# Fewer, wider output products in the first attention, a reordered dense block and an earlier start of the second mixture's units

## What was changed

Three stages change. In the first attention the output product takes `Wo` as the stationary operand and both blocks of a pair as 256 moving columns, every second step; its result stands turned, so after each pair ScalarE copies it to `yT`, TensorE turns it back, and VectorE adds it at the start of a step. In the dense block TensorE's order is turn(0), up(0), turn(1), down(0), up(1), down(1), each block is turned as soon as it is normalised, and the norm multiplies by gamma before `rstd` is there and fuses the last two operations. In the second mixture the positions stand in the bank `cb[1]`, so that their products come before the first plain fp32 output; unit 1 has a plain output too, without hi and lo values; and hidden products 2 and 3 come one behind the other.

```diff
@@ -343,6 +343,7 @@
             total = sb("total", [P, 4, NG])
             r = sb("r", [P, 4, NG])
             oT = sb("oT", [P, 2, 8, P])
+            yT = sb("yT", [P, PT2])
             raw = [sb(f"raw{j}", [P, 3 * P]) for j in range(2)]
             one = sb("one", [P, 1])
             k_hi, k_lo = (sb(n, [P, B * NKV], F32R) for n in ("k_hi", "k_lo"))
@@ -354,7 +355,7 @@
             yb = ps("y", (P, 4, P))
             names = ("x_hi_out", "x_lo_out", "w_hi_out", "w_lo_out", "w_hi_late", "w_lo_late", "fill_done", "fill_out",
                      "scores_done", "biased", "max_done", "exp_done", "sum_done", "recip_done", "normed", "turn_done",
-                     "turned_out", "pv_done", "oT_out", "y_done", "x_out", "bo_added", "k_split", "blk_hi_done",
+                     "turned_out", "pv_done", "oT_out", "y_done", "yT_out", "y_turned", "x_out", "bo_added", "k_split", "blk_hi_done",
                      "blk_lo_done", "blk_hi_stored", "blk_lo_stored", "ld", "cast", "one_set", "landed0", "landed1",
                      "cv_done", "cv_out")
             S = {n: sem(n) for n in names}
@@ -433,7 +434,7 @@
 
                 for what in range(3):
                     fill(0, what)
-                for n in range(G + OUT):
+                for n in range(G + OUT + 1):
                     f, b = divmod(n, 2)
                     if n < G:
                         pe.wait_ge(S["fill_out"], 3 * f + 2)
@@ -476,17 +477,22 @@
                                            start=True, stop=True)
                             if h >= 2:
                                 mm.then_inc(S["pv_done"], 1)
+                    t = n - OUT - 1
+                    if 0 <= t < G and t % 8 == 7:
+                        pe.wait_ge(S["yT_out"], t // 8 + 1)
+                        for k in range(2):
+                            mm = pe.transpose(yb[:, 2 + k, :], yT[:, P * k:P * k + P], ident)
+                        mm.then_inc(S["y_turned"], 1)
                     t = n - OUT
-                    if 0 <= t < G:
-                        i, hg, b = t // 8, (t // 2) % 4, t % 2
-                        if t == 0:
+                    if 0 <= t < G and t % 2 == 1:
+                        i, hg = t // 8, (t // 2) % 4
+                        if t == 1:
                             pe.wait_ge(ld_rest, 16 * REST_LOADS)
                         pe.wait_ge(S["oT_out"], t + 1)
                         if hg == 0 and i >= 1:
                             pe.wait_ge(S["x_out"], i)
                         for c in (2 * hg, 2 * hg + 1):
-                            mm = pe.matmul(yb[:, b, :], oT[:, b, c, :], wo[:, c, :], start=(c == 0 and b == 0),
-                                           stop=(c == 7 and b == 1))
+                            mm = pe.matmul(yb[:, 0:2, :], wo[:, c, :], oT[:, :, c, :], start=(c == 0), stop=(c == 7))
                         mm.then_inc(S["y_done"], 1)
 
             @block.scalar
@@ -527,7 +533,12 @@
                 for what in range(3):
                     fill_out(0, what)
                 rows_high(1, PAIRS - 1)
-                for n in range(G + VALUE):
+                for n in range(G + OUT + 1):
+                    t = n - OUT - 1
+                    if 0 <= t < G and t % 8 == 7:
+                        act.wait_ge(S["y_done"], 4 * (t // 8) + 4)
+                        act.activation(yT[:, :], yb[:, 0:2, :].rearrange("p b d -> p (b d)"),
+                                       ACT.Copy).then_inc(S["yT_out"], 1)
                     t = n - TURN
                     if 0 <= t < G:
                         act.wait_ge(S["turn_done"], t + 1)
@@ -564,7 +575,14 @@
                         dve.wait_ge(S["w_hi_out"], 3 * hg + what + 1)
                         dve.tensor_tensor(part(w_lo, what, hg), raw_part(what, hg),
                                           part(w_hi, what, hg).bitcast(F32), ALU.subtract).then_inc(S["w_lo_out"], 1)
-                for n in range(G + OUT + 1):
+                for n in range(G + OUT + 2):
+                    t = n - OUT - 2
+                    if 0 <= t < G and t % 8 == 7:
+                        i = t // 8
+                        dve.wait_ge(S["y_turned"], i + 1)
+                        dve.wait_ge(S["bo_added"], 1)
+                        xp = x_all[:, 2 * i:2 * i + 2, :]
+                        dve.tensor_tensor(xp, yb[:, 2:4, :], xp, ALU.add).then_inc(S["x_out"], 1)
                     if n < G:
                         hg = (n // 2) % 4
                         dve.wait_ge(S["scores_done"], 2 * n + 2)
@@ -589,16 +607,9 @@
                     if 0 <= t < G:
                         dve.wait_ge(S["pv_done"], 2 * t + 2)
                         if t >= 8:
-                            dve.wait_ge(S["y_done"], t - 7)
+                            dve.wait_ge(S["y_done"], t // 2 - 3)
                         hg, b = (t // 2) % 4, t % 2
                         dve.tensor_copy(oT[:, b, 2 * hg:2 * hg + 2, :], ob[:, 0:2, :]).then_inc(S["oT_out"], 1)
-                    t = n - OUT - 1
-                    if 0 <= t < G and t % 8 == 7:
-                        i = t // 8
-                        dve.wait_ge(S["y_done"], t + 1)
-                        dve.wait_ge(S["bo_added"], 1)
-                        xp = x_all[:, 2 * i:2 * i + 2, :]
-                        dve.tensor_tensor(xp, yb[:, 0:2, :], xp, ALU.add).then_inc(S["x_out"], 1)
                     if n == 0:
                         rows_low(1, PAIRS - 1)
 
@@ -1397,7 +1408,7 @@
             names = ("vm_set", "v_all_done", "v_all_out", "qk_done", "qk_out", "q_ready", "v_done", "v_out", "kb_done", "scores_done",
                      "max_done", "shifted", "exp_done", "turn_done", "turned_out", "pv_done", "recip_done", "normed",
                      "oT_done", "oT_out", "y_done", "step", "var_ready", "rstd_ready", "h_ready", "hT_done", "hT_out",
-                     "up_done", "relu_done", "down_done", "pick_landed", "pick_cast")
+                     "up_done", "relu_done", "down_done", "x_ready", "pick_landed", "pick_cast")
             S = {n: sem(n) for n in names}
             pick_f = top.enter_context(nc.sbuf_tensor("b1_pick_f", [CKV, E0 * P], F32))
             block = st.enter_context(nc.Block())
@@ -1486,24 +1497,34 @@
                     pe.matmul(sbk[2 + b // HB][:, P * (b % HB):P * (b % HB) + P], oT[:, P * b:P * b + P],
                               wout[:, :], start=True, stop=True).then_inc(S["y_done"], 1)
 
-                for h in range(2):
-                    pe.wait_ge(S["h_ready"], h + 1)
+                def turn(h):
                     for b in range(HB * h, HB * h + HB):
+                        pe.wait_ge(S["h_ready"], b + 1)
                         mm = pe.transpose(tb[h][:, b % HB, :], hh[:, b, :], ident)
                     mm.then_inc(S["hT_done"], 1)
+
+                def up(h):
                     pe.wait_ge(S["hT_out"], h + 1)
                     for f in range(NF):
                         if h == 1:
                             pe.wait_ge(S["relu_done"], f + 1)
                         pe.matmul(sbk[f][:, :], w1[:, P * f:P * f + P], hT[:, HT * h:HT * h + HT],
                                   start=True, stop=True).then_inc(S["up_done"], 1)
-                for h in range(2):
+
+                def down(h):
                     for b in range(HB * h, HB * h + HB):
                         for f in range(NF):
                             pe.wait_ge(S["relu_done"], NF * h + f + 1)
                             mm = pe.matmul(pv[h][:, P * (b % HB):P * (b % HB) + P], rl[:, f, P * b:P * b + P], w2[:, f, :],
                                            start=(f == 0), stop=(f == NF - 1))
                     mm.then_inc(S["down_done"], 1)
+
+                turn(0)
+                up(0)
+                turn(1)
+                down(0)
+                up(1)
+                down(1)
 
             @block.scalar
             def _(act):
@@ -1639,17 +1660,19 @@
                 def halves(ap):
                     return [ap[:, HB * h:HB * h + HB, :] for h in range(2)]
 
-                def norm(k, h):
+                def norm(k, h, dst, add, done):
 
                     of_half = range(HB * h, HB * h + HB)
                     own_values(*[dve.bn_stats(st6[:, b, :], y[:, b, :]) for b in of_half])
                     own_values(*[dve.bn_aggr(mv[:, b, :], st6[:, b, :]) for b in of_half])
                     dve.tensor_scalar(var[:, HB * h:HB * h + HB], mv[:, HB * h:HB * h + HB, 1], LN_EPS, None,
                                       ALU.add).then_inc(S["var_ready"], 1)
+                    own_values(*[dve.scalar_tensor_tensor(out=y[:, b, :], in0=y[:, b, :], scalar=mv[:, b, 0:1], in1=gamma,
+                                                          op0=ALU.subtract, op1=ALU.mult) for b in of_half])
                     dve.wait_ge(S["rstd_ready"], k + 1)
-                    own_values(*[dve.tensor_scalar(y[:, b, :], y[:, b, :], mv[:, b, 0:1], rstd[:, b:b + 1],
```

(77 more changed lines are left out.)

## What the kernel has to compute

```python
x = x + L0_attn(layernorm(x))       # 16 heads of 64, relative bias; out @ Wo + bo
x = x + L0_xattn(...); x = x + L0_ffn(...)
x = x + L1_attn(layernorm(x))       # strided attention, then the dense block:
    h = layer_norm(x + attn_out, gamma, beta)
    return layer_norm(h + relu(h @ W1 + b1) @ W2 + b2, gamma, beta)
x = x + L1_xattn(...)
x = x + L1_ffn(layernorm(x))        # 8 experts, 2 for each row:
    logits = xt @ Wg; gates = softmax(logits)
    # idx1, idx2: best and second best; pos1, pos2: running counts per expert, kept if < C
    h = gelu(xe @ W1 + b1); ye = h @ W2 + b2
    out = ye[idx1, pos1] * (w1 * keep1) + ye[idx2, pos2] * (w2 * keep2)
```

## Baseline

| what | value |
|---|---|
| time, median of 3 runs | 582.07 us (581.82 to 584.65) |
| the profiled execution's own time | 586.07 us |
| its span | 584.3 us |
| TensorE matmul busy | 482.6 us (83%) |
| VectorE, ScalarE, GpSimd busy | 372.1, 335.4, 264.1 us |

### One profiled run, no edit

How to read it: one execution, slowest core, us unless ns; L and a number is a source line. 1 busy time by engine, 2 the same in 40 slices (tenths; PEclk the granted TensorE clock), 3 DMA queues, 4 the chain that set the end, 5 groups by cost and what they waited for, 6 DMA issues and landing times. The chain is left out here.

```text
span 584.3 us, 10052 instructions
## 1 busy us (share of the span) xinstructions
PE 482.6 (83%) x3221; PEld 370.9 (63%) x3221; DVE 372.1 (64%) x906; ACT 335.4 (57%) x659; POOL 264.1 (45%) x294
## 2 busy tenths in 40 slices
PE   4699999998688858899986995927678687999996
PEld 2578787876466636688853674524456474777774
DVE  4777777764737635466654676377437467788875
ACT  3787676765447745355543452404447465888883
POOL 1799687767335640566643900012001471354410
PEclk9799999999759976999995998877779957999999
DMA  6605332333264000544414000002660001121101
GB/s 190 210 24 151 94 101 84 92 89 101 75 145 121 1 2 2 156 134 130 123 38 121 1 1 0 1 14 69 169 163 1 2 1 37 37 59 51 36 0 36
DMA packets 34689, 41.81 MB, mean 72 GB/s; under 512 B 5178, under 2 KB 26612, under 8 KB 34420
## 3 DMA queue, kind: packets, MB, share of 16 engines
q1 hardware_dynamic: 33796, 40.65, 25.2%
q10 hardware_dynamic: 848, 0.60, 0.4%
HBM read 30.70 MB, written 8.18 MB: 67 GB/s over the span
## 5 line engine op out<-in xcount | busy, mean ns | idle before, releaser
L1251 POOL TENSOR_TENSOR e_gc<-e_g,e_c 128x512 f32<-128x512 f32 x32 | 42.0, 1313 | 42.3 <-ACT e_g L1234 22.4
L1995 DVE TENSOR_TENSOR e_h_lo<-e_h,e_h_hi 128x512 fp32r<-128x512 f32 x60 | 51.0, 881 | 15.1 <-ACT e_h_hi L1856 15.0
L944 ACT ACTIVATE x_pT<-x_turn 77x1024 f32<-77x1024 f32 x32 | 32.6, 1020 | 33.4 <-PE x_turn L890 33.4
L1852 ACT ACTIVATE e_h<-e_h,m_b 128x512 f32<-128x512 f32 x64 | 43.5, 686 | 11.0 <-PE e_h L1754 10.9
L546 ACT ACTIVATE a_p<-xn_all,a_least 128x128 f32<-128x128 f32 x128 | 40.7, 390 | 6.1 <-DVE a_least L578 6.0
L890 PE MATMUL x_turn<-consts,x_p 128*77 128x128 f32 x256 | 40.1, 306 | 4.5 <-ACT x_p L949 4.5
L692 POOL TENSOR_TENSOR a_p<-a_p,a_r 128x512 f32<-128x512 f32 x32 | 33.3, 1040 | 20.1 <-DVE a_r L587 20.1
L890 PEld LDWEIGHTS x_turn<-consts,x_p 128*77 128x77 f32 x256 | 32.0, 165 | 14.2 <-ACT x_p L949 12.1
L1210 ACT ACTIVATE e_h_hi<-e_h 128x512 fp32r<-128x512 f32 x34 | 21.5, 632 | 33.8 <-DVE e_h L1293 28.2
L1299 DVE TENSOR_TENSOR e_h_lo<-e_h,e_h_hi 128x512 fp32r<-128x512 f32 x34 | 23.8, 699 | 26.3 <-ACT e_h_hi L1210 26.3
L575 DVE TENSOR_TENSOR xn_all<-a_score,w_bias 128x256 f32<-128x256 f32 x64 | 24.1, 419 | 23.0 <-PE a_score L445 23.0
(11 more groups left out here) (302 smaller groups left out, 1471.2 us busy)
## 6 DMA issues: line engine op xcount, KB each, us to landing
e_c<-spread SPq DMA_DIRECT2D x32, 256.0 KB, 3.3
x_ks<-kstack SPq DMA_DIRECT2D x16, 462.0 KB, 5.7
kstack<-a_blk_hi SPq DMA_DIRECT2D x32, 154.0 KB, 3.1
m_w<-in_L_ffn_W SPq DMA_DIRECT2D x16, 256.0 KB, 3.0
a_raw<-in_experts SPq DMA_DIRECT2D x17, 192.0 KB, 2.4
kstack<-a_blk_lo SPq DMA_DIRECT2D x16, 154.0 KB, 2.8
su_reversed<-scratch SPq DMA_DIRECT2D x1, 1024.0 KB, 5.9
w_wkv<-in_L_attn_Wkv SPq DMA_DIRECT2D x1, 1024.0 KB, 8.1
```

Source lines behind the costliest of these rows:

```text
L944: act.activation(pT[k % 2][:, :, :], tb[0:NKV, :, :], ACT.Copy).then_inc(S["turned_out"], 1)
L1251: pool.tensor_tensor(gc[k % 2][:, :], g[u % 2][:, :], c[k % NC][:, :], ALU.mult).then_inc(S["weighted"], 1)
L1852: act.activation(h[half][f], hb[f][:, :], ACT.Gelu, bias=b1[j][:, f:f + 1]).then_inc(S["gelu_done"], 1)
L1995: dve.tensor_tensor(h_lo[half][f][:, :], h[half][f], h_hi[half][f][:, :].bitcast(F32), ALU.subtract).then_inc(S["lo_done"], 1)
```

## Measured

The edit saved 2.7% of the run time.

The changed kernel takes 565.72 us (median of 4 runs, 564.95 to 569.21) against 581.95 us (580.88 to 584.65) before: ratio 0.9726, 95% interval 0.9673 to 0.9779, so 12.9 to 19.0 us less.

What follows compares the result with a forecast made beforehand. The prediction took three stages, following one another on the path that sets the end, to bound the kernel: 582 less 4.5 (attention), 6 (dense block) and 4 (second mixture) gives 567.6 us, stated as 568.0, range 562.5 to 574.5.

Steps and rivals of the forecast that it cites:

- the whole wait of TensorE on VectorE's addition: First attention: the 1.27 us wait, once for each later pair, goes, saving 3.8 us.
- the other engines are nearly full: First attention: with the other engines nearly full, the stage's savings were counted as only -4.5 us.
- the wider product net of its turning back: First attention: 256-column passes every second step save 0.25 us sixteen times, 4 us; four turnings back cost 1.5.
- The mechanism in the norm: Dense block: in each norm the gamma product moves into the 1.12 us wait for GpSimd and an addition goes, -1.2.
- the start of the count: Dense block: both norms stand behind the down products, 11.8 us, 5.9 each; one now hides under the second half's products.
- products wait on Relu: Dense block: TensorE takes about half of the hidden time back, as products wait on Relu; block counted at -6 us.
- the position products come first and the routing goes on earlier: Second mixture: position products no longer wait for the 3.60 us plain output, so routing goes on about 2 us earlier.
- a plain output fills the 3.04 us gap ahead of the weight turning: Second mixture: a plain output fills the gap; without the clock's fall to 1.2 GHz unit 2 gains up to 2.5 us.
- The third step: Second mixture: one three-part output of some 2.8 us goes.
- the pacing of hidden product 3: Second mixture: ScalarE's Gelu and copy then pace units 2 and 3; stage counted at -4 us.
- The rival on the other side: Paced units 2 and 3 leave TensorE at 1.2 GHz, about 5 us more each; ends at 586; chance of slower 0.03.

## Looking back

### Why the prediction was right, and where its steps missed

The main cause: three stages that follow one another each lost idle time of TensorE, and their gains add. With only the attention changed the kernel took 576.4 us against 582.2, with only the dense block 573.8, with only the second mixture 579.6; the product of the three ratios is 0.971, and the whole change measured 0.973 (565.7 against 582.0 us, forecast 568.0). The dense block is the largest: 37.3 us became 30.0, the same in the trace of the whole change and of that part alone.

**Attention: -4.5 forecast, -4.4 measured, in part by luck.** The prediction took the whole wait of TensorE on VectorE's addition, three times 1.27 us, as gain, and 4 us for the wider product less 1.5 for turning back; of these 6.3 us it counted 4.5, because the other engines are nearly full. The wait was sized right. With the addition alone moved to the start of VectorE's step, the time from GpSimd's first addition of a bias to the last addition to `x_all` fell from 100.2 to 96.4 us.

The step that missed is the wider product net of its turning back: 2.5 us in the forecast, 0.2 in the traces (96.2 us with both). In the middle of the stage the forecast holds: from one wide product to the next takes 6.83 us (85.30 to 92.13), and two steps with the narrow product take 7.07 (81.94 to 89.01). Three things take this back. In the last steps, which have no projections left, nothing is saved (5.8 and 4.3 us a pair of steps against 5.9 and 4.2). Each of the first three turnings back costs 0.37 us (7.20 us for the pair of steps, 64.43 to 71.63). And at the end the product, ScalarE's copy, the turning and the addition stand one behind the other: 3.3 us from the last value product to the last addition (137.57 to 140.86) instead of 1.9 (138.44 to 140.37).

The stage's lengths hide this, as they end in the cross attention. With the addition alone moved it took 103.8 us, with the wider product too 101.9, and 1.7 of these 1.9 us lie behind the last addition. There VectorE idles 0.69 us before, 2.01 with the addition alone moved, 0.32 with both. In the first two the next norm starts 0.5 us behind the landing of the last store of the key blocks (144.60 to 145.11, and 142.29 to 142.81). That store took 2.8 us to land before and 4.1 us where only the addition was moved, with a 16 KB instruction transfer beside it at 140.0 us; no other of the eight traces has one beside this store. That the transfer held up the store is argued from this one case. The medians (577.5 us with the addition alone moved, 576.4 with both, ratios to the kernel before 0.988 to 0.996 and 0.986 to 0.994) do not part the two either.

**Dense block: -6 forecast, -7.3 measured.** The mechanism in the norm was right: gamma goes into the wait for GpSimd, which fell from 1.12 to 0.18 us, and one addition goes. What was mis-sized is where it counts. A norm with its first addition took 5.9 us and takes 4.5 to 4.6 us, so 1.4 us each, not 1.2; and one of the norms stands ahead of the products, a place that the forecast did not count: the first turning starts 6.8 us after the block's start (355.54 - 348.79), before 8.9 (363.49 - 354.63 in the trace before). Of these 2.1 us, 1.4 are the norm's and 0.7 come from turning the first block as soon as it is normalised. With the new norm and the old order the block took 31.9 us: 5.4 us of the 7.3 go with the norm and the turning block by block.

The step that failed is the start of the count, that both norms at the end stand behind the down products and one of them now hides, with the reason given for the order's small share, that products wait on Relu and TensorE takes half of the hidden time back. The trace shows one such wait of 0.3 us. The products even took 0.9 us less from the first turning to the last down product (18.7 against 19.6 with the new norm in the old order), since TensorE no longer waits 0.83 us for the copy of the turned rows ahead of the second up product. The order's share is small because the old order hid most of a norm too. TensorE's row for both down products in the kernel before:

```profile
376.21 7.31 PE L1504 MATMUL b_pv<-a_w,a_keys_or_relu 128*128 128x128 f32 x64
```

They end at 383.52 us, and the first half's addition and norm had started at 380.05: 3.5 us of the 11.8 that the forecast put behind the products ran beside them. With the new norm in the old order it is again 3.5, of 4.5 us. The new order hides all of it, 1 us more at the end, and with the removed wait the order comes to 1.9 us.

**Second mixture: -4 forecast, -4.0 between the two traces, -2 to -4 against all of them.** The forecast named three steps: the position products come first and the routing goes on earlier, a plain output fills the 3.04 us gap ahead of the weight turning, and one three-part output goes. The first two hold. The weight turning comes 18.0 us after the stage's start instead of 20.0, as the position products no longer stand behind the plain output. And the gap's removal keeps TensorE's clock: before, the granted clock fell behind the 3.04 us wait, and unit 2's hidden product ran at 1.2 GHz. Windows of the kernel before, from the turning to that product and over it (columns: window and length, busy time and count of TensorE, its weight loads, VectorE, ScalarE, GpSimd, granted clock, DMA share, GB/s):

```profile
488.92:491.08 2.16, 1.05 (x10) 0.63 (x10) 2.16 (x3) 1.02 (x1) 1.70 (x2) 0.67 0.00 0
491.08:496.50 5.42, 5.42 (x14) 3.97 (x12) 4.29 (x5) 3.89 (x7) 1.09 (x1) 0.50 0.01 3
```

and of the changed kernel, over the second plain output and over the hidden products of units 2 and 3:

```profile
471.00:475.00 4.00, 3.96 (x17) 1.97 (x17) 0.05 (x1) 1.02 (x1) 0.00 (x0) 1.00 0.00 0
475.00:481.00 6.00, 6.00 (x27) 4.61 (x26) 3.69 (x5) 5.50 (x11) 1.51 (x2) 1.00 0.62 170
```

0.50 is 1.2 GHz, 1.00 is 2.4 GHz; one unit's hidden product lasts 5.5 us at the first and 2.9 at the second. The Trainium skill, "TensorE: Matmul & The Clock Gate", Part 1, says that the throttled state is the default and activity releases it; the traces agree, the clock falling in or behind the idle stretch and staying up where plain outputs fill it.

The sizes of both steps hang on when the clock rises at the stage's start. The 24 matmuls of the first two hidden products took 8.6 us in the trace before and in the one with only the new norm, and there the untouched mixture took 110.8 us. With only the attention part, only the dense part or only the early addition they took 7.1 to 7.5 us, the turning came at 18.5 to 18.9 us, unit 2's hidden product took 4.6 to 4.8 us instead of 5.5, and the untouched mixture took 108.7 to 109.3 us. In the kernels with the positions first those 24 matmuls took 8.2 to 8.6 us, but there TensorE then waits 0.6 to 1.0 us for the routing on VectorE. So a gain of 4 to 4.7 us is measured against the late clock, 2 to 3 us against the early one. In all five traces with the old mixture the clock fell ahead of unit 2, in none of the three with the positions first.

The third step failed: that a three-part output of some 2.8 us goes (it is 3.0 in the traces). With the positions moved alone, unit 1 keeping its three-part output, the stage took 106.1 us, against 106.6 with the whole mixture part and 110.8 in the trace before. The plain output put in its place lasts 3.65 us and delays unit 2's start from 20.0 to 22.2 us after the stage's start. And behind it the pipeline is short of low parts: output 2 takes 4.0 us instead of 3.0, with a wait of 0.49 us on VectorE, whose three low parts took 4.70 us while GpSimd split the next expert's weights; the one just ahead of them took 0.69. The forecast blamed ScalarE for the pacing of hidden product 3; in the trace that product ran unpaced, both in 5.7 us, and the pacing struck output 2 by VectorE. The Trainium skill, "GPSIMD Engine Reference", Key points, says that GpSimd shares its SBUF interfaces with VectorE, with contention where a VectorE instruction has two SBUF inputs; the low part is such an instruction, and the trace of the changed kernel agrees. Two windows of it, one over the low part just ahead, with the transfers busy and GpSimd idle, and one over the third of the three, with the transfers idle and GpSimd busy (columns as above):

```profile
478.35:479.04 0.69, 0.69 (x5) 0.57 (x4) 0.69 (x1) 0.69 (x2) 0.00 (x0) 1.00 0.88 172
482.62:484.14 1.52, 1.09 (x4) 0.48 (x3) 1.52 (x3) 1.52 (x4) 1.44 (x2) 1.00 0.00 0
```

Of the 56 low parts of this stage the 30 with no split beside them took at most 0.69 us each, the 26 with one up to 1.78. So transfers are not the reason, and the split costs some 2.6 of the 4.70 us, an estimate (4.70 less three times 0.69). No run took the split away.

**Not a gain of the change:** the traces differ by 19.9 us, the medians by 16.2. The two cross attentions, code unchanged, were 4.3 us shorter in the second trace. With only the attention changed cross attention 1 took 72.8 us, with only the dense block 73.9, with only the mixture 74.5, and 77.0 in the trace before, the longest of eight kernels. The profiled execution of before took 586.07 us itself, 4 above its median. The unchanged mixture likewise was 108.7 to 110.8 us, so that its gain is not fixed better than 2 to 4 us.

The rival on the other side, units 2 and 3 staying at 1.2 GHz, did not come about, since TensorE had no long gap ahead of them.

### What to carry to other kernels

Where stages follow one another, sum the idle time of the bounding engine stage by stage and undo each part alone: gains added here within 0.2%, with each ratio known to 0.3 to 0.9%. When an order is changed to hide work, subtract what the old order hid already. When a product is made wider at the price of a copy and a turning back, price the last round by itself, where nothing hides that chain (here 3.3 us instead of 1.9). A stage's length can end with something else than the change, here the landing of a store: compare up to the last changed instruction before a difference is shared out. When an idle gap is filled, the clock behind it is part of the gain (here 2.6 of 4.7 us up to unit 4, against the trace with the lowest clock), and the cheapest filler is work that was due anyway: with small products ahead of a long one the whole gain was there, and replacing a three-part product by a slower plain one added nothing.

### What the runs showed of the hardware that was not expected

- The same code differs from trace to trace in some stages and not in others: cross attention 1 was 72.8 to 77.0 us and the mixture 108.7 to 110.8 where not touched, while the untouched dense block was 37.3 to 37.5 and the untouched first attention 106.3 to 106.4. The mean granted clock over cross attention 1 was 0.83 in the 77.0 us trace and 0.85 in the 72.8 and 74.2 us ones. The Trainium skill, "TensorE: Matmul & The Clock Gate", Part 1, says that the number of slow matmuls of one kernel varies from run to run; the traces agree, as the first 24 matmuls of the untouched mixture's hidden products took 7.1 to 8.6 us.
- A wait of 1.11 us of TensorE left the clock up where long products stood ahead of it (matmuls of 0.39 us behind it); waits of 3.04 and 1.11 us with the turning of 0.65 us between them did not (0.63 us behind them).
- A subtraction on VectorE with two inputs in SBUF (128 x 512 fp32) takes 0.69 us alone and up to 1.78 us while GpSimd splits weights; busy transfers beside it left it at 0.69.
- The last store of the first attention took 2.8 us to land, and 4.1 us in the one trace where a 16 KB instruction transfer ran beside it; the next stage started 0.5 us behind its landing.
- A plain fp32 output of four 128 x 128 by 128 x 512 products takes eight passes and 3.65 us, the same in three fp32r parts twelve passes and 3.0 us.
